# Key and value weights loaded beside the query blocks, first latents in four pieces ahead of the last query store, first two key blocks side by side

## Chip, core and metric

One core of a Trainium2 chip runs the whole program in one launch. The metric is the device time of that launch in microseconds (us); less is better. Engines are named as the profile does: PE is TensorE, PEld its weight loads, DVE is VectorE, ACT is ScalarE, POOL is GpSimd and SP is SyncE, which here only starts DMAs.

## What is computed

Eight batches of 100 tokens with 2048 features go through a cross-attention layer with 722 context rows a batch, a feed-forward layer with gated low ranks, a channel mask made from the 60 largest context values of each row, and a mixture layer. The change touches the first of these:

```python
q = (latents @ Wq.T)                       # latents: the layer-normalised x, 8 x 100 x 2048
hidden = concatenate([context, latents])   # 722 + 100 = 822 keys a batch
k = hidden @ Wk.T                          # 4 key heads of 96
v = hidden @ Wv.T
out = softmax(q k^T / sqrt(96)) v          # 16 heads, 4 to a key head
x = x + out @ Wo.T
# ... and later, of the same context: the 60 largest of 722 in each row,
# of which the first 100 columns are kept as a mask
```

## The kernel before

Every product is made of three fp16 products: a 32-bit operand is split into a high part (ACT copies it to fp16) and a low part (DVE or POOL takes the difference), and high times high, high times low and low times high are added up on PE.

The program has a phase of queries and then phases by batch. In the query phase twelve blocks of 128 query features (`QB` = 12) are computed, each 96 matmuls over 16 slices of the feature axis (`J` = 16). Blocks use two pairs of PSUM banks in turn. When a block is done, ACT and DVE evacuate it (`query_hi`, `query_lo`), and SP stores it to memory (`store_q`). In between ACT and DVE split the weights of the next block (`split_w`, `weight_lo`), and DVE works on the mask: `search(n)` makes n "levels" of a search for the 60th largest value, each two passes over 622 columns and some small steps. There are 320 levels in all (64 pairs of rows by 5), and tables say how many stand at which place: `QUERY_LEVELS` for the query phase (40), `COUNTS` for the batch phases (25 in the first). All engines run their lists in order.

Behind the query weights in SP's list, in the time of the last two query blocks, come the weights of keys and values, `wkv`, in eight parts (one part: two of the 16 slices). SP loads a part into the query weights' buffer `w32`, ACT makes its high part, DVE its low part. The layer-normalised x, `y`, has been stored to memory early on (`y_dram`), because the batch phases put context and latents side by side in `c16`, which lies over `y`. So nothing can be written to `c16` before PE has finished the last query block (`acc_done` at `ACC2`).

The first batch phase computes three key blocks of 128 features (`key_unit`, 16 units of six matmuls each, one for each slice), then seven value blocks. Units are numbered, three of them to a "slot" `k`, and ACT and DVE evacuate key blocks at the slots of `K_SLOT` (6, 11, 16). Key block 0 uses PSUM banks 2 and 3, block 1 banks 0 and 1, block 2 banks 2 and 3 again. A unit needs its slice of the context (loaded by `load_c` into a ring of five, split by ACT and then POOL for even slices, DVE for odd ones) and the latents' columns of that slice (`load_latents`).

In SP's list the order at the seam is: last query store, a context load for the search (`load_next_pairs`), the latents of all 16 slices in two DMAs, then the ring of context slices:

```python
store_q(QB - 1, 1)
load_next_pairs(None, QB - 1)
sp.wait_ge(y_stored, 32)
sp.wait_ge(acc_done, ACC2)
load_latents(0)
```

Of the kernel before, what the change touches and what calls it, by code (L numbers as in the profile page):

```python
# [22 lines left out]
ACT = mybir.ActivationFunctionType  # L23
# [41 lines left out]
def build(nc, a):  # L65
# [7 lines left out]
    with ctx:  # L73
# [43 lines left out]
        first, at = weights_and_norm("_1", region_c)  # L117
        (q_stage,), at = row(at, ("q_stage", [P, 2, 2, NT], F16))
# [68 lines left out]
        w_hi, w_lo = sem("w_hi"), sem("w_lo")  # L187
        acc_done = sem("acc_done")
# [7 lines left out]
        lat_loaded = sem("lat_loaded")  # L196
        k_moved = [sem(f"k_moved{m}") for m in range(KB)]
# [49 lines left out]
        N_KV = QB  # L247
        N_O = N_KV + J // 2
# [16 lines left out]
        K_SLOT = (6, 11, 16)  # L265
        V_SLOT = (24, 25, 29, 30, 30)
# [15 lines left out]
        def room_at(b, at, k):  # L282

            r = k % SC
            taken = 1.1 * (k in K_SLOT) + 0.6 * (k in V_SLOT)
# [8 lines left out]
        QUERY_LEVELS = (4,) * 9 + (2, 1, 1)  # L294
# [93 lines left out]
        def _(sp):  # L388
# [41 lines left out]
            def store_q(m, par):  # L430
                sp.wait_ge(acc_evac, m + 1)
                sp.dma_start(q_dram[:, bass.ds(m * P, P), :].rearrange("l p t -> p l t"),
                             q_stage[:, par, :, :]).then_inc(q_stored[par], 16)

            def query_moves(i):
                for par in range(2):
                    if i > 0:
                        load_next_pairs(None, 2 * i + par - 1)
                    sp.wait_ge(w_lo, 2 * i + par + 1)
                    load_block(a["wq"], 2 * i + 2 + par, par)  # L440
                    store_q(2 * i + par, par)

            query_moves(0)
            for l in range(2):
# [3 lines left out]
            for i in range(1, QB // 2 - 1):  # L448
                query_moves(i)
            for c in range(J // 2):  # L450
                if c == 0:
                    load_next_pairs(None, QB - 3)
                if c == 4:
                    store_q(QB - 2, 0)
                if c == 5:
                    load_next_pairs(None, QB - 2)
                sp.wait_ge(w_lo, N_KV + c - 1)
                sp.dma_start(w32[1][:, c % 2].rearrange("p j o -> p (j o)")[:, 0:4 * KD],
                             a["wkv"][c]).then_inc(w_loaded[c % 2], 16)
            store_q(QB - 1, 1)  # L460
            load_next_pairs(None, QB - 1)

# [4 lines left out]

# [1685 lines left out]
```

## Time and profile before

| | us |
|---|---|
| median of 3 runs | 2322.93 (2321.09 to 2323.62) |
| profiled execution, its own time | 2325.53 |
| span of the profile | 2323.7 |
| PE busy | 2041.1 |
| DVE busy | 1621.9 |
| ACT busy | 689.4 |
| POOL busy | 699.7 |

The span runs from the first to the last instruction of the profiled execution. Busy time counts instructions of an engine, and a wait belongs to the engine that stands still. Times in the rows further down are from the span's start.

### The profile page before, as it was taken

To read this page: it belongs to the slowest core of one execution; us is meant where nothing else is said; L and a number is where in the kernel's file an instruction comes from. 1 tells how busy PE (TensorE), PEld (TensorE's weight loads), DVE (VectorE), ACT (ScalarE), POOL (GpSimd) and SP (SyncE) were. 2 spreads that over 40 slices of the span, in tenths; PEclk is the share of its full clock that TensorE was granted. 3 is DMA by queue.
4 is the path that set the end of the run, shared out by engine and by line. 5 is a ranking of instruction groups with operands and counts; after the bars stand their busy time and mean duration, and the time that the engine had idled before them with its cause. 6 is when DMAs were issued, how large, how long until landed. Compare 5 with 4: busy or idle time off the path is not lost.

```text
span 2323.7 us, 33507 instructions
## 1 busy us (share of the span) xinstructions
PE 2041.1 (88%) x11772; PEld 1182.8 (51%) x11772; DVE 1621.9 (70%) x4314; ACT 689.4 (30%) x1399; POOL 699.7 (30%) x566
## 2 busy tenths in 40 slices
PE   2799699999999999999999999899796899993177
PEld 2355355555555555555555555455454455552023
DVE  4877677887887878978878688587356342226774
ACT  3311312323224223232242232233233111114670
POOL 5400011324224233242242332122233210015590
PEclk9999899999999999999999999999897999996587
DMA  5163544324125333342342223544332121110002
GB/s 239 53 219 132 183 150 124 93 66 142 53 68 151 71 77 114 82 135 68 70 140 70 76 87 65 173 167 128 118 134 65 47 114 60 54 54 0 1 0 114
DMA packets 140995, 229.88 MB, mean 99 GB/s; under 512 B 69250, under 2 KB 94082, under 8 KB 136322
## 3 DMA queue, kind: packets, MB, share of 16 engines
q1 hardware_dynamic: 136260, 220.04, 30.6%
q0 software_dynamic: 4608, 8.20, 1.4%
q8 instruction: 73, 1.20, 0.2%
q14 instruction: 54, 0.44, 0.1%
HBM read 191.89 MB, written 26.21 MB: 94 GB/s over the span
## 4 chain that ended last, share of the span: by engine, by line
PE 73%; DVE 14%; issue 4%; POOL 4%; DMA 2%; ACT 2%; DVEq 0%; SPq 0%; POOLq 0%; ACTq 0%
PE acc L1127 16%; PE acc L1086 16%; PE acc L1140 11%; PE acc L1241 8%; PE acc L1152 5%; PE stp L1199 4%; PE pvo L1214 4%; DVE over L1569 4%; PE sco L1179 2%; POOL acc_s L618 2%; POOL y L627 1%; DVE maps L1945 1%; PE sco L1225 1%; PE acc L1330 1%; POOL xc L742 1%
## 5 line engine op out<-in xcount | busy, mean ns | idle before, releaser
L1569 DVE TENSOR_SCALAR_CACHE_REDUCE over<-t,best 128x622 f16<-128x622 f32 x640 | 521.7, 852 | 0.9
L1086 PE MATMUL acc<-y,w 128*128 128x400 f16 x2688 | 462.4, 334 | 17.9 <-POOL y L627 15.8
L1127 PE MATMUL acc<-c,wkv 128*128 128x411 f16 x2304 | 429.5, 339 | 20.4 <-DMA c<-latent_split 20.4
L648 POOL TENSOR_TENSOR p<-p,p 128x400 f16<-128x400 f32 (+1 forms) x224 | 218.9, 977 | 675.0 <-ACT p L873 674.6
L1086 PEld LDWEIGHTS acc<-y,w 128*128 128x128 f16 x2688 | 262.3, 98 | 215.3 <-POOL y L627 17.5
L1140 PE MATMUL acc<-wkv,c 128*128 128x384 f16 (+1 forms) x1920 | 345.8, 333 | 0.0
L1127 PEld LDWEIGHTS acc<-c,wkv 128*128 128x128 f16 x2304 | 223.1, 98 | 199.5 <-issue 28.4
L871 ACT ACTIVATE p<-stp 128x400 f32<-128x400 f32 (+1 forms) x224 | 112.5, 502 | 649.8 <-PE stp L1199 647.0
L1140 PEld LDWEIGHTS acc<-wkv,c 128*128 128x128 f16 (+1 forms) x1920 | 189.2, 101 | 131.6 <-issue 18.9
L618 POOL TENSOR_TENSOR acc_s<-acc_s,x 128x800 f32<-128x800 f32 x48 | 92.2, 1920 | 349.0 <-DVE x L1821 260.3
L1661 DVE TENSOR_REDUCE head_max<-sco 100x1 f32<-100x822 f32 x128 | 129.3, 1010 | 73.2 <-PE sco L1179 72.7
L1506 DVE SCALAR_TENSOR_TENSOR w<-w,w 128x2048 f16<-128x2048 f32 x30 | 71.0, 2366 | 148.2 <-ACT w L786 148.2
L1214 PE MATMUL pvo<-p,v 128*97 128x400 f16 (+1 forms) x672 | 152.1, 335 | 0.0
L1698 DVE TENSOR_TENSOR c<-c,c 128x722 f16<-128x722 f32 x64 | 98.1, 1536 | 58.3 <-ACT c L864 58.0
L641 POOL TENSOR_TENSOR c<-c,c 128x722 f16<-128x722 f32 x64 | 109.3, 1717 | 85.6 <-ACT c L864 85.4
L1152 PE MATMUL acc<-wkv,c 128*128 128x384 f16 x768 | 128.6, 326 | 0.0
L670 POOL DMA_DIRECT2D crucial_mask<-m_stage x32 | 24.8, 776 | 332.2 <-DVE m_stage L1593 325.5
L864 ACT ACTIVATE c<-c 128x722 f16<-128x722 f32 x128 | 100.4, 806 | 46.2 <-DMA c<-ctx 37.1
L1241 PE MATMUL acc<-oT_a,w_a 128*128 128x400 f16 x576 | 104.9, 337 | 8.1 <-issue 4.9
L873 ACT ACTIVATE p<-stp 128x400 f16<-128x400 f32 (+1 forms) x224 | 111.3, 497 | 0.0
L1241 PE MATMUL acc<-oT,w_a 128*128 128x400 f16 x576 | 99.6, 337 | 11.2 <-DMA oT<-attended_split 11.2
L786 ACT ACTIVATE w<-w 128x2048 f16<-128x2048 f32 x30 | 57.1, 1905 | 167.2 <-PE acc L1086 149.9
(221 smaller groups left out, 2602.1 us busy)
## 6 DMA issues: line engine op xcount, KB each, us to landing
t<-ctx SPq DMA_DIRECT2D x64, 722.0 KB, 4.4
c<-ctx SPq DMA_DIRECT2D x128, 361.0 KB, 3.8
w_a<-wo SPq DMA_DIRECT2D x32, 768.0 KB, 4.4
w<-w SPq DMA_DIRECT2D x16, 1024.0 KB, 4.7
w<-wq SPq DMA_DIRECT2D x12, 1024.0 KB, 6.7
x<-x SPq DMA_DIRECT2D x5, 1600.0 KB, 10.9
latent_split<-y SPq DMA_DIRECT2D x2, 3200.0 KB, 16.0
c<-latent_split SPq DMA_DIRECT2D x16, 400.0 KB, 6.5
```

What stands on the lines that cost most here:

```text
L618: nc.gpsimd.tensor_tensor(acc_s[:, :], acc_s[:, :], blk(x, j), ALU.add).then_inc(sum_done, 1)
L648: nc.gpsimd.tensor_tensor(p16[0:w, k % 4, 1, :], p32[0:w, k % 2, :], p16[0:w, k % 4, 0, :], ALU.subtract).then_inc(plo_done, 1)
L871: nc.scalar.activation(p32[0:w, k % 2, :], stp[0:w, 0:GT], ACT.Exp, scale=SCALE).then_inc(exp_done, 1)
L873: nc.scalar.activation(p16[0:w, k % 4, 0, :], stp[0:w, 0:GT], ACT.Exp, scale=SCALE).then_inc(exp_done, 1)
L1086: mm = nc.tensor.matmul(acc[0:rows, bank + h, 0:NH_TOK], wb[:, l, j, :], rhs[:, j, r, half(h)], start=(j == 0 and l == 0 and r == 0), stop ...
L1127: mm = nc.tensor.matmul(acc[:, K_BANK[m] + h, 0:SH], wkv[:, l, j, m * P:(m + 1) * P], c16[:, r, j, half(h, SH)], start=(j == 0 and l == 0 ...
L1140: mm = nc.tensor.matmul(acc[0:w, V_BANK[n], 0:KD], c16[:, l, j, keys], wkv[:, r, j, KD:2 * KD], start=(j == 0 and (l, r) == (0, 0)), stop= ...
L1152: mm = nc.tensor.matmul(acc[0:w, V_BANK[n], 0:KD], c16[:, l, j, keys], wkv[:, r, j, KD:2 * KD], start=(j == 0 and (l, r) == (0, 0)), stop= ...
L1214: mm = nc.tensor.matmul(pvo[0:HD + 1, 0:GT], v16[0:w, l, c, kv, :], p16[0:w, k % 4, r, :], start=(c == 0 and (l, r) == (0, 0)), stop=(c == ...
L1241: mm = nc.tensor.matmul(acc[:, bank, 0:NH_TOK], wb[:, l, j, :], rhs[:, r, j, :], start=(j == 0 and (l, r) == (0, 0)), stop=(j == QB - 1 an ...
L1569: nc.vector.tensor_scalar(over[:, side, :], t32[:, 2 * (q % TR) + side, NQ:NC], lst[:, side, probe:probe + 1], None, ALU.is_gt, ALU.add, a ...
L1661: nc.vector.tensor_reduce(head_max[0:NQ, h:h + 1], sco[0:NQ, :, 0:SH], AX.XY, ALU.max)\
```

## The change

The parts of `wkv` get buffers of their own (`kv32`, laid over the layer norm's `xc` and `yt`, which are free by then) and semaphores of their own. SP loads part m - 2 in query block m, ACT and DVE split part m - 3 in block m, for m from 3 to 10. The levels of the query phase are dealt out anew (still 40). At the seam the latents of the first batch come in four pieces of four slices, two DMAs each, with one load of the context ring behind each piece, and the last query store comes after them. ACT evacuates the last query block after its first context slice. DVE's five memsets of constants stand between its context slices, no longer ahead of them. The loops of SP and ACT over query blocks are written out. In the first batch key blocks 0 and 1 are computed unit by unit in turn, block 1 one slice ahead, and both are evacuated at slot 11.

```diff
+        kv32 = [buf[:, :, :].rearrange("p a t -> p (a t)")[:, 0:4 * KD] for buf in first[5:7]]
...
+        K_FIRST = (11, 11, 16)
+        FIRST_KEYS = [(1, 0)] + [(m, j + m) for j in range(J - 1) for m in range(2)][:-1] + [(0, J - 1), (1, J - 1)]
...
-        QUERY_LEVELS = (4,) * 9 + (2, 1, 1)
+        QUERY_LEVELS = (4,) * 7 + (3, 3, 3, 3, 0)
...
+            def load_kv(c):
+
+                if c > 1:
+                    sp.wait_ge(kv_lo, c - 1)
+                sp.dma_start(kv32[c % 2], a["wkv"][c]).then_inc(kv_loaded[c % 2], 16)
...
+            def first_latents(g):
+                js = slice(4 * g, 4 * g + 4)
+                for l in range(2):
+                    sp.dma_start(c16[:, l, js, NC:NS], y_dram[l][:, js, 0:NQ]).then_inc(lat_first[g], 16)
+
             sp.wait_ge(y_stored, 32)
             sp.wait_ge(acc_done, ACC2)
-            load_latents(0)
+            for g in range(4):
+                first_latents(g)
+                load_c(g + CR)
+            store_q(QB - 1, 1)
+            for j in range(4, J):
+                load_c(j + CR)
+            load_next_pairs(None, QB - 2)
+            load_next_pairs(None, QB - 1)
...
+            for m in range(2, QB - 1):
+                split_w(m + 1, 1 - m % 2, 1, m)
+                act.wait_ge(q_stored[m % 2], m // 2 * 16)
+                query_hi(m, m % 2)
+                if 3 <= m < J // 2 + 3:
+                    kv_part_hi(m - 3)
...
             def key_unit(b, m, j):
-                if m == 0:
-                    if j == 0:
-                        pe.wait_ge(lat_loaded, b * 32 + 32)
-                        pe.wait_ge(w_lo, N_O)
+                if b == 0 and m < 2:
+                    pe.wait_ge(kv_lo, j // 2 + 1)
+                    pe.wait_ge(lat_first[j // 4], 32)
+                elif m == 0 and j == 0:
+                    pe.wait_ge(lat_loaded, b * 32)
+                if m == 0 or b == 0:
                     pe.wait_ge(*lo_part(b, j))
...
             def filler(b, u):
-                if u < K_UNITS:
+                if b == 0 and u < 2 * J:
+                    key_unit(b, *FIRST_KEYS[u])
+                elif u < K_UNITS:
...
+            for m in range(2, QB - 1):
                 weight_lo(m + 1, 1 - m % 2, 1)
                 query_lo(m, m % 2)
+                if 3 <= m < J // 2 + 3:
+                    kv_part_lo(m - 3)
                 search(QUERY_LEVELS[m])
```

Three places of the order of instructions, as the built programs have it. On SP, where the query phase ends (`q_split` is the query store, `w_1_68<-wkv` a part of the key and value weights, `t_99` a load for the search, `c_85<-latent_split` the latents, `c_98` the context ring), in the kernel before:

```order
L432 DMA q_split<-q_stage 128x2x800 [waits acc_evac]
L458 DMA w_1_68<-wkv 128x1536 [waits w_lo] x4
L432 DMA q_split<-q_stage 128x2x800 [waits acc_evac]
L458 DMA w_1_68<-wkv 128x1536 [waits w_lo] x4
L432 DMA q_split<-q_stage 128x2x800 [waits acc_evac]
L415 DMA t_99<-ctx 128x2x722 [waits topk_step]
L466 DMA c_85<-latent_split 128x16x100 [waits acc_done,y_stored]
L466 DMA c_85<-latent_split 128x16x100
L407 DMA c_98<-ctx 128x722 [waits c_lo_even,q_stored1,q_stored0]
L407 DMA c_98<-ctx 128x722 [waits c_lo_odd]
```

The same place on SP in the changed kernel:

```order
L437 DMA q_split<-q_stage 128x2x800 [waits acc_evac]
L420 DMA t_99<-ctx 128x2x722 [waits topk_step]
L437 DMA q_split<-q_stage 128x2x800 [waits acc_evac]
L474 DMA c_85<-latent_split 128x4x100 [waits acc_done,y_stored]
L474 DMA c_85<-latent_split 128x4x100
L412 DMA c_98<-ctx 128x722 [waits c_lo_even]
L474 DMA c_85<-latent_split 128x4x100 x2
L412 DMA c_98<-ctx 128x722 [waits c_lo_odd]
L474 DMA c_85<-latent_split 128x4x100 x2
L412 DMA c_98<-ctx 128x722 [waits c_lo_even]
L474 DMA c_85<-latent_split 128x4x100 x2
L412 DMA c_98<-ctx 128x722 [waits c_lo_odd]
```

The weights are gone from this place, the latents follow directly on the store of block 10, each piece with one context load behind it, and a search load and the last query store no longer stand ahead of them.

On DVE at the same place (`need` and `bad` end the last level of the query phase, `kT_even`, `kT_odd`, `v_89` and `neg_max` are memsets of constants, `c_85<-c_98` the low part of an odd context slice), in the kernel before:

```order
L1603 SCALAR_TENSOR_TENSOR need<-need,kept 128x16
L1606 SCALAR_TENSOR_TENSOR bad<-need,bad 128x16
L1764 MEMSET neg_max 128x50
L1764 MEMSET kT_even 4x3288
L1764 MEMSET kT_odd 4x3288
L1764 MEMSET v_89 128x28 x2
L1698 TENSOR_TENSOR c_85<-c_98,c_85 128x722 x8
L1569 TENSOR_SCALAR over,above<-t_99,best 128x622 x2
```

The same place on DVE in the changed kernel:

```order
L1618 SCALAR_TENSOR_TENSOR need<-need,kept 128x16
L1621 SCALAR_TENSOR_TENSOR bad<-need,bad 128x16
L1521 SCALAR_TENSOR_TENSOR q_stage<-acc,q_stage 128x800
L1709 TENSOR_TENSOR c_85<-c_98,c_85 128x722
L1720 MEMSET v_89 128x28
L1709 TENSOR_TENSOR c_85<-c_98,c_85 128x722
L1720 MEMSET v_89 128x28
L1709 TENSOR_TENSOR c_85<-c_98,c_85 128x722
L1720 MEMSET neg_max 128x50
L1709 TENSOR_TENSOR c_85<-c_98,c_85 128x722
L1720 MEMSET kT_even 4x3288
L1709 TENSOR_TENSOR c_85<-c_98,c_85 128x722
```

The evacuation of the last query block comes directly ahead of the first context slice, and a memset stands behind each of the first five slices.

On PE, where key blocks 0 and 1 end and key block 2 begins (a row with `x5` is the rest of a unit, `x95` the rest of a block), in the kernel before:

```order
L1127 MATMUL acc<-c_85,wkv 128x411 [waits c_lo_odd]
L1127 MATMUL acc<-c_85,wkv 128x411 x5
L1127 MATMUL acc<-c_85,wkv 128x411 [waits acc_evac]
L1127 MATMUL acc<-c_85,wkv 128x411 x95
L1127 MATMUL acc<-c_85,wkv 128x411 [waits acc_evac]
L1127 MATMUL acc<-c_85,wkv 128x411 x95
```

The same place on PE in the changed kernel:

```order
L1140 MATMUL acc<-c_85,wkv 128x411 [waits c_lo_odd,lat_first3,kv_lo]
L1140 MATMUL acc<-c_85,wkv 128x411 x5
L1140 MATMUL acc<-c_85,wkv 128x411 [waits acc_evac,c_lo_even]
L1140 MATMUL acc<-c_85,wkv 128x411 x5
L1140 MATMUL acc<-c_85,wkv 128x411 [waits c_lo_odd]
L1140 MATMUL acc<-c_85,wkv 128x411 x5
L1140 MATMUL acc<-c_85,wkv 128x411 [waits c_lo_even]
```

Before, block 1 stood between blocks 0 and 2, with 96 matmuls. Now the last unit of block 1 alone, six matmuls, stands between the end of block 0 and the wait with which block 2 begins.

## Rows read from the trace of the kernel before

**Rows 1.** Page, part 1: busy time, share, instructions of TensorE, its weight loads, VectorE.
```profile
PE 2041.1 (88%) x11772; PEld 1182.8 (51%) x11772; DVE 1621.9 (70%) x4314; ACT 689.4 (30%) x1399; POOL 699.7 (30%) x566
```

**Rows 2.** Waits of TensorE, whole span: total us, times, longest us.
```profile
PE sco L1179 <- DVE o L1686: 24.7, 13, 3.5
PE acc L1127 <- DMA c<-latent_split: 20.4, 1, 20.4
```

**Rows 3.** TensorE in time: start, us, work, idle before.
```profile
142.61 130.09 PE L1086 MATMUL acc<-y,w 128*128 128x400 f16 x768 [1.03 <-DVE w L1506]
293.09 53.56 PE L1127 MATMUL acc<-c,wkv 128*128 128x411 f16 x288 [20.39 <-DMA c<-latent_split]
```

**Rows 4.** Chain that ended last, 240 to 300 us: start, us, what.
```profile
278.24 1.76 DVE wkv L1506
...
280.90 1.57 DVE over L1569 x4
...
284.86 8.14 DMA c<-latent_split
```

**Rows 5.** Stretches: us, busy time by engine, granted clock, DMA share, GB/s.
```profile
274.00:275.00 1.00, 0.00 (x0) 0.00 (x0) 0.00 (x0) 1.00 (x1) 0.00 (x0) 0.93 0.80 319
...
298.00:299.00 1.00, 1.00 (x6) 0.40 (x4) 0.72 (x1) 0.00 (x0) 0.00 (x0) 0.63 1.01 396
```

**Rows 6.** SyncE issuing, 92 to 300 us: start, us, what.
```profile
284.24 4.33 SPq L466 DMA_DIRECT2D c<-latent_split  x2
```

**Rows 7.** Groups by line and shape, 0 to 420 us: count, busy us, mean ns.
```profile
L1506 DVE SCALAR_TENSOR_TENSOR w<-w,w 128x2048 f16<-128x2048 f32 x12 | 28.4, 2365 | 7.6 <-ACT w L786 7.6
...
L1506 DVE SCALAR_TENSOR_TENSOR wkv<-w,wkv 128x1536 f16<-128x1536 f32 x8 | 14.1, 1756 | 13.5 <-ACT wkv L825 13.5
...
L825 ACT ACTIVATE wkv<-w 128x1536 f16<-128x1536 f32 x8 | 11.9, 1483 | 22.7 <-DMA w<-wkv 22.7
...
L1506 DVE SCALAR_TENSOR_TENSOR q_stage<-acc,q_stage 128x800 f16<-128x800 f32 x12 | 11.9, 991 | 24.2 <-ACT q_stage L804 24.2
...
L864 ACT ACTIVATE c<-c 128x722 f16<-128x722 f32 x32 | 25.0, 804 | 23.7 <-DMA c<-ctx 19.1 <-PE acc L1152 4.1
...
L641 POOL TENSOR_TENSOR c<-c,c 128x722 f16<-128x722 f32 x16 | 27.2, 1708 | 30.4 <-ACT c L864 30.3
...
L1698 DVE TENSOR_TENSOR c<-c,c 128x722 f16<-128x722 f32 x16 | 19.8, 1245 | 15.4 <-ACT c L864 15.4
...
L1764 DVE MEMSET kT_even<- 4x3288 f16 x1 | 2.8, 2798 | 0.7 <-issue 0.7
...
L1506 DVE SCALAR_TENSOR_TENSOR k_stage<-acc,k_stage 128x822 f16<-128x822 f32 x3 | 3.0, 1015 | 6.8 <-ACT k_stage L842 6.8
...
L842 ACT ACTIVATE k_stage<-acc 128x822 f16<-128x822 f32 x3 | 2.6, 856 | 37.5 <-PE acc L1127 37.5
```

**Rows 8.** VectorE in time, 140 to 175 us: start, us, work.
```profile
142.54 0.99 DVE L1506 SCALAR_TENSOR_TENSOR q_stage<-acc,q_stage 128x800 f16<-128x800 f32 x1
...
153.51 2.27 DVE L1506 SCALAR_TENSOR_TENSOR w<-w,w 128x2048 f16<-128x2048 f32 x1
```

**Rows 9.** VectorE in two stretches: us, busy, granted clock, DMA share, GB/s.
```profile
124.80:141.00 16.20, 11.71 (x46) 1.00 1.04 372
158.40:174.70 16.30, 13.08 (x46) 1.00 0.22 74
```

**Rows 10.** Page, part 6: DMA issues, KB each, median us from issue to landing.
```profile
c<-ctx SPq DMA_DIRECT2D x128, 361.0 KB, 3.8
...
c<-latent_split SPq DMA_DIRECT2D x16, 400.0 KB, 6.5
```

**Rows 11.** DMA issues of the whole span, the nearest smaller piece.
```profile
kT_even<-k_stage SPq DMA_DIRECT2D x8, 102.8 KB, 3.2
```

**Rows 12.** Timeline, 292 to 312 us: the first block loaded, the last low part.
```profile
293.94 0.81 ACT L864 ACTIVATE c<-c 128x722 f16<-128x722 f32 x1 [11.54 <-DMA c<-ctx]
...
307.53 1.18 DVE L1698 TENSOR_TENSOR c<-c,c 128x722 f16<-128x722 f32 x1 [1.01 <-ACT c L864]
```

More of the change, by code:

```diff
@@ L196, in build @@
         lat_loaded = sem("lat_loaded")
+        lat_first = [sem(f"lat_first{n}") for n in range(4)]
         k_moved = [sem(f"k_moved{m}") for m in range(KB)]
@@ L246, in build @@
         ACC5 = ACC4 + 1 + J
[L247 to L248 removed]
+        N_O = QB
         N_OB = N_O + J
@@ L284, in room_at @@
             r = k % SC
-            taken = 1.1 * (k in K_SLOT) + 0.6 * (k in V_SLOT)
+            taken = 1.1 * (K_FIRST if b == 0 else K_SLOT).count(k) + 0.6 * (k in V_SLOT)
             if at is None:
@@ L447, in _ @@
                 sp.dma_start(y_dram[l], y[:, :, l, :]).then_inc(y_stored, 16)
[L448 to L461, printed above, removed]
+            for m in range(2, QB - 1):
+                query_moves(m)
             def load_latents(b):
@@ L491, in load_queries @@
                         .then_inc(q_loaded, 16)
-            for par in range(2):
-                sp.wait_ge(q_stored[par], QB // 2 * 16)
             def loads(b, at, odd):
-                for j in range(J if at is None else 0):
-                    load_c(b * J + j + CR)
                 for k in range(LAST):
@@ L888, in phase2 @@
                 if at is None:
-                    for j in range(J):
+                    context_hi(b, 0)
+                    act.wait_ge(q_stored[1], 16 * (QB // 2 - 1))
+                    query_hi(QB - 1, 1)
+                    for j in range(1, J):
                         context_hi(b, j)
@@ L904, in phase2 @@
                             context_hi(b, j)
-                    if b is not None and k in K_SLOT:
-                        key_hi(b, K_SLOT.index(k))
+                    for m in range(KB if b is not None else 0):
+                        if k == (K_FIRST if b == 0 else K_SLOT)[m]:
+                            key_hi(b, m)
                     if b is not None:
@@ L1703, in phase2 @@
                 if at is None:
+                    query_lo(QB - 1, 1)
+                    search(QUERY_LEVELS[QB - 1])
                     for j in range(1, J, 2):
                         context_lo_odd(b, j)
+                        for t, value in KEPT_ROWS[j // 2:j // 2 + 1]:
+                            nc.vector.memset(t, value).then_inc(set_done, 1)
+                    dve.wait_ge(set_done, 8)
                 for k in range(LAST):
@@ L1731, in phase2 @@
                         value_lo(at, SC - 1)
-                    if b is not None and k in K_SLOT:
-                        key_lo(b, K_SLOT.index(k))
+                    for m in range(KB if b is not None else 0):
+                        if k == (K_FIRST if b == 0 else K_SLOT)[m]:
+                            key_lo(b, m)
                     if b is not None:
```

79 lines of the change are left out of this document (32 added, 47 removed).

## The prediction

> **What bounds the kernel now.** I read the page's first part, the waits of TensorE, TensorE in time, the chain and then the queues at the seam. PE is busy for 88% of the span [rows 1], so time is gained where PE stands still or runs at its lower clock. One wait of 20.4 us is for the latents, once [rows 2]. In time it lies between the last query block, which ends at 142.61 + 130.09 = 272.70, and the first key block at 293.09 [rows 3]. The chain says what fills it: the last part of the key and value weights on DVE at 278.24, search levels after the evacuation of the last query block (280.90), and the latents, 8.14 us from their issue to their landing [rows 4]. So PE's wait is mostly SP's list: the latents may start when PE ends at 272.70, and their first DMA is issued at 284.24 [rows 6]. The stand has a second price. The granted clock falls in the stretch 274 to 275 (0.93 of full, so most of it at 2.4 GHz and the end at 1.2), and only in 298 to 299 (0.63) does it come back [rows 5]. 0.63 means the lower level until about 298.7, so PE works 5.6 us at half speed after 293.09, a loss of 2.8 us. The three key blocks take 53.56 us with it [rows 3], hence 16.9 us a block and 1.06 us a unit at the upper level.
>
> **The change, part by part.** Call PE's end of the last query block E (272.70).
>
> *The wait at the seam.* Two things must come after E before the first unit: the high and low part of context slice 0, ACT 0.80 and POOL 1.71 us [rows 7], with handovers about 2.7 us; and the first piece of latents. SP now stands at that wait with nothing ahead of it, and 100 KB instead of 400 KB go in each DMA. No row shows a 100 KB piece of runs this short. From below, 102.8 KB of keys land 3.2 us after issue [rows 11]; from above, 400 KB of latents take 6.5 us [rows 10]. The longer DMAs' difference, 6.5 - 3.2 = 3.3 us for 300 KB, makes some 1.1 us for 100 KB, so most of 3.2 us does not scale with size. The second DMA of the pair is issued behind the first, by its share of 4.33 us for two of 400 KB [rows 6] about half a microsecond later (2.2 us each, a quarter of it). I take 3.2 + 0.6 + 0.2 for the wait itself = 4.0 us, near the lower end, since the queue is empty then. Bounds for the wait: 3.0 to 8.1 (as before from issue to landing). Gain: 20.4 - 4.0 = 16.4 us.
>
> The Trainium skill's page "DMA: Bandwidth & Descriptors", section "Anatomy of one DMA", puts a fixed part of about 2.0 us on every DMA and the bytes at 436 GB/s on top, which speaks against cutting two DMAs into eight; rows 10 and 11 agree with a fixed part (2.1 us by the step above). By the page alone a piece of 100 KB would land 2.2 us after its issue, an estimate, and the sum below would come out at 2307.5.
>
> The later pieces are covered. Each is issued behind a context load that waits for a low part, at about E + 3, E + 4.5 and E + 6, and lands some 4 us on. PE needs slice 4 after eight units, over 8 us of its work, slice 8 after sixteen. If that cover went, each piece would cost its 4 us.
>
> *The clock.* Before, the clock fell 2.2 us into the stand, so a stand of 4 us should see it fall too, and I find nothing that shortens the slow start by much. I take 2.5 us instead of 2.8; bounds 0 and 2.8. Gain 0.3 us.
>
> *Key blocks side by side.* Each slice now feeds two units, 2.1 us of PE. Context arrives faster: in the kernel before, ACT takes up the first slice that was loaded at the seam at 293.94 and DVE ends the last low part at 307.53 + 1.18 = 308.71 [rows 12], 14.8 us for eleven slices, 1.3 each. So PE does not starve. But block 2 uses the banks of block 0, and only one unit of block 1 (1.06 us) is left to hide the evacuation of block 0, where a whole block of 16.9 us did before. The least that PE waits is ACT 0.86 + DVE 1.02 [rows 7] + handovers 0.3 - 1.06 = 1.1 us. More if DVE is late: seven search levels now lie ahead of that evacuation. Four levels take 153.51 - 142.54 - 0.99 = 10.0 us [rows 8], so seven take 17.5. DVE begins them when the last low part is made. The first load of the ring is issued at E + 2.7 and lands 3.8 us later [rows 10], from there 14.8 us as above, and 2 us for the pieces of latents in between and the two long memsets (2.8 us each [rows 7]), which now lie among the slices: E + 23.3, levels done at E + 40.8, evacuation done at E + 41.9. PE ends block 1 at E + 4.0 + 2 x 16.9 + 2.5 = E + 40.3. I take a wait of 2.0 us; bounds 1.1 and 6 (DVE later by 4). Loss 2.0 us. With a wait this short the clock may or may not fall; I take 0.3, bounds 0 and 2.8 as at the seam.
>
> *Weights beside the query blocks.* Eight times ACT 1.48 and DVE 1.76 us [rows 7] move into blocks of 16.26 us (130.09 / 8 [rows 3]). DVE's list for a block with four levels: evacuation 0.99, weights' part 1.76 with 0.6 of waiting for ACT (1.48 - 0.99 and a handover), levels 10.0, low part of the next query weights 2.37 = 15.7 us. That is covered by 0.5 us a block in blocks with four levels and 3 us in those with three; PE has one block more in hand because the banks alternate. Without cover each microsecond over would count once a block. The DMAs (768 KB more a block) meet a share of 1.04 between 124.8 and 141.0, and 0.22 from 158.4 to 174.7 [rows 9]; in the full stretch the part stands behind the weights that PE needs next. The first search loads keep their place, the last comes some 13 us later than before and DVE needs it only after five levels. Cost: 0.
>
> *Written-out loops, the moved store, the memsets.* The store's data are needed at slot 16; the memsets go on DVE time counted above. 0.
>
> Sum: -16.4 - 0.3 + 2.0 + 0.3 = -14.4 us. The profiled execution took 2325.53 by its own time, so 2311.1; it stands 2.6 us above the median of the runs, which gives **2308.5 us**.
>
> Does the gain stay? From E on DVE has the same 25 levels in the batch phase and the same 40 before, and it too begins its context slices earlier: at once behind the evacuation of the last query block, where search levels and two memsets of 2.8 us stood between, and that evacuation is itself no longer late. The two engines that pace each other are moved by nearly the same amount, so I expect nothing to be taken back.
>
> **Rivals.**
> *A. The pieces are no faster than the whole.* If the first pair, with the ring's loads behind it, lands as late as before (8.1 us [rows 4]), the seam gains 12.3: 2312.6. For it: runs as short as in the big DMAs. Against: 3.2 us for 102.8 KB.
> *B. DVE is late at block 2.* Slices end at E + 27 rather than 23, PE waits 6 us and the clock falls once more (2.8 us): 4.0 + 2.5 = 6.5 us worse, 2315.0. For it: the memsets and the loads on one ring.
> *C. All goes well.* Stand of 3.0, no slow start, a wait of 1.1: 4.7 us better, 2303.8. Against: a stand of 3.0 is still longer than the 2.2 us at which the clock fell.
> *D. The gain is given back.* PE already waits 24.7 us in 13 pieces for DVE's part of the attention [rows 2]; if DVE, not PE, paces the batches, these grow and the time is about 2322.9. Against: DVE moves too.
> *E. Slower.* ACT's list holds the part of the weights ahead of the next query weights; if each load comes late, query weights, DVE's list and PE are late with it. A part that nothing hides costs its load (3.8 us by a context load of half its size [rows 10]) and ACT's 1.48, less 0.5 of cover: 4.8 us a block, 38 in eight, less the block in hand (16.3). 22 us lost against 14.4 gained give 2330.6. It decides from 3.8 us a block ((14.4 + 16.3) / 8). Against: 15.7 of 16.26 us, and loads one block ahead.
>
> **How the numbers follow.** Forecast 0.60 (its own range 2306 to 2311), A 0.12, B 0.12, C 0.08, D 0.05, E 0.03. The range 2304.0 to 2315.0 takes in the forecast, A, B and half of C, and leaves out about 0.12. 0.2% of the time, 4.6 us, is about what a measurement of this kernel can tell from no change. Faster by more: forecast, A, B and C, 0.92. Within it: D, 0.05. Slower: E, 0.03.
>
> **What the changed profile would show.** Right: one stand of PE of 3 to 5 us at the first key unit, ended by the latents or POOL's low part; a second of 1 to 3 us at the 33rd unit, ended by DVE's `k_stage`; query blocks of 16.26 us still; the parts of the weights on DVE between 143 and 262; 24.7 us of waits for DVE in later batches little changed. Wrong: PE waiting inside the query blocks (E), a first piece landing over 6 us after its issue (A), more than 4 us at the 33rd unit (B), or later waits that grow by what the seam gives (D).

## The result, and the profile after

The changed kernel takes 2310.55 us, median of 5 runs (2309.3 to 2312.08), against 2322.64 us of the kernel before (5 runs): a ratio of 0.9949, 95% interval 0.9934 to 0.9964. It was run twice more, with the experiments: 2307.92 against 2322.07 (0.9935, 0.9919 to 0.9951) and 2309.03 against 2323.41 (0.9936, 0.9921 to 0.995). So the gain is 12.1, 14.2 and 14.4 us. The forecast was a gain of 14.4 us and a time of 2308.5, and 2310.55 lies inside its range of 2304.0 to 2315.0. The way there was not the one forecast, as the profile shows. Its execution has a span of 2308.7 us and a time of 2310.55.

The page's first part, as [rows 1]:
```profile
PE 2038.7 (88%) x11772; PEld 1181.1 (51%) x11772; DVE 1626.8 (70%) x4314; ACT 689.3 (30%) x1399; POOL 697.0 (30%) x566
```
TensorE's waits over the whole span, as [rows 2] (total us, times, longest us):
```profile
PE sco L1194 <- DVE o L1697: 24.7, 13, 3.5
...
PE acc L1140 <- DVE k_stage L1521: 6.7, 1, 6.7
...
PE acc L1140 <- DMA c<-latent_split: 3.5, 1, 3.5
```
The 20.4 us for the latents have become 3.5, and there is a new wait of 6.7 us for VectorE's evacuation of a key block. The 24.7 us in 13 pieces stand as before: the later batches' waits for VectorE have not grown.

TensorE in time, as [rows 3] (start, us, work, idle before and its releaser):
```profile
141.98 32.65 PE L1097 MATMUL acc<-y,w 128*128 128x400 f16 x192 [0.43 <-DVE w L1521]
174.92 32.65 PE L1097 MATMUL acc<-y,w 128*128 128x400 f16 x192 [0.28 <-DVE w L1521]
...
276.35 33.90 PE L1140 MATMUL acc<-c,wkv 128*128 128x411 f16 x192 [3.46 <-DMA c<-latent_split]
316.96 19.63 PE L1140 MATMUL acc<-c,wkv 128*128 128x411 f16 x96 [6.71 <-DVE k_stage L1521]
336.43 3.74 PE L1153 MATMUL acc<-wkv,c 128*128 128x384 f16 x22
```
Two query blocks with weights beside them take 32.65 us, 16.3 us a block as before, with idle times of 0.43 us or less ahead of them, and the last block ends at 276.35 - 3.46 = 272.89, where it ended at 272.70 before. The two key blocks side by side take 33.90 us, which is full speed; the third takes 19.63 where the same 96 matmuls take 17.05 at full speed (in the runs below). The first value unit starts at 336.43; in the trace of before it started at 346.49.

Stretches, as [rows 5] (us, busy time of the five engines, granted clock, DMA share, GB/s):
```profile
274.00:275.00 1.00, 0.00 (x0) 0.00 (x0) 0.42 (x1) 1.00 (x2) 1.00 (x1) 1.00 0.82 133
...
298.00:299.00 1.00, 1.00 (x7) 0.54 (x6) 1.00 (x2) 0.00 (x0) 0.00 (x0) 1.00 1.23 338
...
316.00:317.00 1.00, 0.04 (x1) 0.07 (x2) 1.00 (x2) 0.00 (x0) 0.00 (x0) 0.50 0.00 0
321.00:322.00 1.00, 1.00 (x4) 0.45 (x3) 0.93 (x5) 0.00 (x0) 0.00 (x0) 0.50 0.65 215
```
The granted clock stays at its upper level (2.4 GHz) through the seam and falls to the lower (1.2 GHz) in the wait at block 2; TensorE then works at the lower clock until past 322. From the start of block 2 to the first value unit are 336.43 - 316.96 = 19.47 us, against 16.88 us at full clock (331.66 - 314.78 in a later run), so this costs 2.6 us.

SyncE issuing at the seam, as [rows 6], and VectorE behind it, as [rows 12]:
```profile
272.97 0.92 SPq L474 DMA_DIRECT2D c<-latent_split  x2
...
277.35 0.98 SPq L474 DMA_DIRECT2D c<-latent_split  x2
...
278.92 2.67 SPq L474 DMA_DIRECT2D c<-latent_split  x2
```
```profile
294.54 3.91 DVE L1709 TENSOR_TENSOR c<-c,c 128x722 f16<-128x722 f32 x3
298.38 0.85 DVE L1584 TENSOR_SCALAR_CACHE_REDUCE over<-t,best 128x622 f16<-128x622 f32 x1
...
315.81 1.00 DVE L1521 SCALAR_TENSOR_TENSOR k_stage<-acc,k_stage 128x822 f16<-128x822 f32 x1
```
The first pair of pieces is issued 0.1 us after TensorE's end, 11.3 us earlier than before. VectorE's last context slice ends at 298.4; seven search levels then take 17.4 us (298.38 to 315.81), and only behind them stands the evacuation that TensorE has been waiting for since 276.35 + 33.90 = 310.25. The fourth pair of pieces took 2.67 us to issue.

The landing of the latents (x count, KB each, median us from issue), as [rows 10]:
```profile
c<-latent_split SPq DMA_DIRECT2D x14, 400.0 KB, 6.7
...
c<-latent_split SPq DMA_DIRECT2D x8, 100.0 KB, 4.1
```
A quarter of the bytes lands in 4.1 us instead of 6.7, as a median of eight with context loads between the pairs on the same ring. The Trainium skill ("DMA: Bandwidth & Descriptors", "Anatomy of one DMA") gives its fixed part and its rate for DMAs issued by GpSimd. Carried over to these, which SyncE issues, as the prediction did, they make 2.2 us of a piece, an estimate; the median here is 4.1, and the measurement decides.

At the first value unit the profile of after is 10.1 us ahead, at the end 15.0. The other 4.9 us came later and mostly from the clock: from the first value unit on, TensorE loses 44.5 us by work at the lower level in the profile of after and 48.3 in that of before (half the time worked there), while its waits differ by 1.0 us in sum. One wait of 3.00 us for VectorE stands in both traces at the same work, with full clock behind it after the change (first row: the changed kernel) and the lower level for part of the time before (second row); the granted clock is the third figure from the end.
```profile
505.00:520.00 15.00, 12.00 (x72) 6.76 (x71) 13.92 (x51) 2.72 (x6) 2.19 (x3) 1.00 0.00 0
```
```profile
515.00:530.00 15.00, 12.00 (x55) 6.23 (x54) 13.11 (x49) 2.66 (x6) 1.31 (x2) 0.77 0.00 0
```
So one pair of profiles doesn't give the gain to better than some 5 us, and the intervals of the ratios are 3.5 us to either side. The experiments are therefore read at one place: from the end of the last query block (E, the first key unit's start less its wait) to the first value unit.

### The profile page after: what moved, and what is told of

It is laid out like the page before. It is cut to its first block, busy times and chain, and to the rows that moved or that the text cites. A ratio compares the mean times of both kernels' runs of the same rounds, so it can differ in the third digit from the quotient of the medians.

```text
span 2308.7 us, 33517 instructions
## 1 busy us (share of the span) xinstructions
PE 2038.7 (88%) x11772; PEld 1181.1 (51%) x11772; DVE 1626.8 (70%) x4314; ACT 689.3 (30%) x1399; POOL 697.0 (30%) x566
## 4 chain that ended last, share of the span: by engine, by line
PE 72%; DVE 15%; issue 4%; POOL 4%; ACT 2%; DMA 1%; SPq 1%; DVEq 0%; POOLq 0%; ACTq 0%
PE acc L1097 16%; PE acc L1140 15%; PE acc L1153 11%; PE acc L1256 8%; PE acc L1165 5%; DVE over L1584 5%; PE stp L1214 4%; PE pvo L1229 4%; PE sco L1194 2%; POOL acc_s L631 2%; POOL y L640 1%; DVE maps L1957 1%; PE sco L1240 1%; PE acc L1345 1%; PE pvo L1066 1%
## 5 line engine op out<-in xcount | busy, mean ns | idle before, releaser
L1153 PE MATMUL acc<-wkv,c 128*128 128x384 f16 (+1 forms) x1920 | 339.0, 328 | 0.0
L1709 DVE TENSOR_TENSOR c<-c,c 128x722 f16<-128x722 f32 x64 | 101.9, 1595 | 56.7 <-ACT c L871 56.2
```

What stands on the lines that cost most here:

```text
L1153: mm = nc.tensor.matmul(acc[0:w, V_BANK[n], 0:KD], c16[:, l, j, keys], wkv[:, r, j, KD:2 * KD], start=(j == 0 and (l, r) == (0, 0)), stop= ...
```

## The experiments

The table has the wait at the seam, the waits inside the first block and the wait at block 2, from each profile in time; the time from E to the first value unit; what of it is left beyond these waits and three blocks at full clock (3 x 16.88 = 50.6 us), most of it the lower clock; and median and ratio of the timed runs. All times are in us.

| kernel | seam | inside | block 2 | rest | E to value | median | ratio (95%) |
|---|---|---|---|---|---|---|---|
| before | 20.39 | 0 | 0 | 2.8 | 73.8 | 2322.6 | 1 |
| changed | 3.46 | 0 | 6.71 | 2.7 | 63.5 | 2310.55 | 0.9949 (0.9934 to 0.9964) |
| changed again | 3.31 | 0 | 3.55 | 1.6 | 59.1 | 2307.92 | 0.9935 (0.9919 to 0.9951) |
| changed, third | 3.24 | 0 | 6.05 | 3.0 | 62.9 | 2309.03 | 0.9936 (0.9921 to 0.995) |
| weights alone | 11.66 | 0 | 0 | 1.5 | 63.8 | 2313.57 | 0.9953 (0.994 to 0.9966) |
| latents whole | 6.73 | 0 | 1.03 | 2.5 | 60.9 | 2310.79 | 0.9946 (0.9933 to 0.9959) |
| keys in turn | 3.38 | 4.0 | 0 | 2.3 | 60.3 | 2311.82 | 0.9943 (0.993 to 0.9956) |
| in turn, memsets behind | 3.25 | 2.1 | 0 | 2.3 | 58.3 | 2308.38 | 0.994 (0.9923 to 0.9957) |
| levels from slot 11 | 3.35 | 0 | 1.10 | 1.6 | 56.7 | 2314.58 | 0.9955 (0.9942 to 0.9969) |
| levels from slot 7 | 3.38 | 0 | 1.03 | 0.1 | 55.2 | 2306.5 | 0.9927 (0.9911 to 0.9944) |
| slot 7, latents whole | 6.72 | 0 | 1.03 | 2.1 | 60.5 | 2308.85 | 0.9941 (0.9923 to 0.996) |
| own banks | 3.30 | 0 | 0 | 1.7 | 55.6 | 2303.3 | 0.992 (0.9905 to 0.9935) |
| own banks, latents whole | 6.74 | 0 | 0 | 1.7 | 59.1 | 2307.23 | 0.9929 (0.9913 to 0.9946) |

**The first group: which edit is worth what.** The theory was that VectorE's levels stand between its slices and the evacuation and make the wait at block 2.

*Levels of the first batch from slot 11 on.*
```diff
-                return (3.2 if k < SLOTS else 2.1) - taken - (k >= SLOTS - SC and r in PEAK_AT) if 5 <= k < 33 else 0
+                return (3.2 if k < SLOTS else 2.1) - taken - (k >= SLOTS - SC and r in PEAK_AT) if 11 <= k < 33 else 0
```


> The routing levels of the first batch may only start at slot 11 of its first stage (they could from slot 5), so that VectorE's evacuation of the first key block no longer stands behind seven levels. All else is the changed kernel. Theory (the wait of 6.7 us at block 2 is VectorE's seven levels of 17.4 us standing between its last context slice and the evacuation): the evacuation comes right behind the slices, the wait at block 2 is at most 2 us, and the clock's fall there costs less than the 2.7 us it cost; first value unit 5 to 8 us earlier, 2303 to 2306 us. Rival 1 (the wait is for TensorE's own end of block 0 and the handover, not for the levels): the wait stays above 5 us and the time within 1.5 us of the changed kernel. Rival 2 (the levels pressed into later slots make TensorE wait for VectorE there): the wait goes, first value unit is as early as the theory says, but waits for VectorE between the first value unit and the end of the batch grow by as much, 2309 to 2312 us.

TensorE in time, and later in the batch:
```profile
312.11 17.05 PE L1140 MATMUL acc<-c,wkv 128*128 128x411 f16 x96 [1.10 <-DVE k_stage L1521]
329.00 14.79 PE L1153 MATMUL acc<-wkv,c 128*128 128x384 f16 x90
...
349.69 0.55 PE L1194 MATMUL sco<-kT_even,q_even 96*100 96x411 f16 x2 [2.62 <-DVE head_max L1672]
```
The wait falls to 1.10 us and block 2 runs at full clock, so the levels ahead of the evacuation are what TensorE waited for. But VectorE stood idle for 13.9 us before that evacuation, and the levels were missing later: the stage from the first value unit to the first attention unit took 61.65 us instead of 56.55, with new waits for VectorE and a fall of the clock, and the stage after it 98.29 instead of 94.68. The time is that of rival 2, 2.6 us above its bound: 5.1 and 3.6 us, 8.7 in all, are given back.

*Keys in turn.*
```diff
-        K_FIRST = (11, 11, 16)
-        FIRST_KEYS = [(1, 0)] + [(m, j + m) for j in range(J - 1) for m in range(2)][:-1] + [(0, J - 1), (1, J - 1)]
+        K_FIRST = K_SLOT
+        FIRST_KEYS = [(m, j) for m in range(2) for j in range(J)]
```


> The first two key blocks one after the other (block 0, then block 1), with the key blocks' slots as in the other batches; the weights, the latent pieces and the order of the loads stay as changed. Theory (VectorE's slices and levels pace this place, and the two blocks side by side only move the wait from the slices to the end of the two blocks): TensorE follows the context slices one by one in block 0 with short waits of 5 to 8 us in sum, no wait at block 1 or at block 2, first value unit within 2 us of the changed kernel's 336.4 us, 2308.5 to 2312 us. Rival 1 (side by side is what covers the late slices): the waits on slices cost 10 us or more with a slow clock, 2314 to 2318 us. Rival 2 (side by side is a loss, the wait at block 2 being its price): the first value unit is 3 us or more earlier, 2304 to 2307.5 us.

```profile
276.03 10.27 PE L1140 MATMUL acc<-c,wkv 128*128 128x411 f16 x48 [3.38 <-DMA c<-latent_split]
288.06 1.21 PE L1140 MATMUL acc<-c,wkv 128*128 128x411 f16 x6 [1.76 <-POOL c L654]
...
293.92 39.20 PE L1140 MATMUL acc<-c,wkv 128*128 128x411 f16 x222 [1.63 <-DVE c L1709]
```
TensorE follows the slices with 4.0 us of short waits, less than the theory's 5 to 8, and then runs through, past both evacuations. E to value is 60.3 us, between the changed kernel's three. The first value unit is 3.5 us earlier than in the first profile of the changed kernel, as rival 2 had it, but 1.3 us later than in its second; it is outside the theory's 2 us of the first, and the time is within the theory's. So side by side neither gained nor lost: it traded short waits on slices for one at block 2.

*The weights alone.* The latents whole behind the last query store and the search loads, context behind them, the last query block's evacuation on ScalarE ahead of the slices, the memsets ahead of the slices, keys in turn. The levels of the query phase stay dealt as in the changed kernel, with none behind the last query block where one stood before.
```diff
+            store_q(QB - 1, 1)
+            load_next_pairs(None, QB - 2)
+            load_next_pairs(None, QB - 1)
             sp.wait_ge(y_stored, 32)
             sp.wait_ge(acc_done, ACC2)
-            for g in range(4):
-                first_latents(g)
-                load_c(g + CR)
-            store_q(QB - 1, 1)
-            for j in range(4, J):
+            for l in range(2):
+                sp.dma_start(c16[:, l, :, NC:NS], y_dram[l][:, :, 0:NQ]).then_inc(lat_first[0], 16)
+            for j in range(J):
                 load_c(j + CR)
...
```


> Of the change only the key and value weights beside the query blocks: the last query store, the whole latents, the context loads, the memsets ahead of the slices and the key blocks in turn stand as in the kernel before. Theory (the wait of 20.4 us at the seam had three parts: the weights' splits on VectorE and ScalarE, the store's way through the ring, and the latents with the slices behind them; without the first the latents still wait for the last query block's evacuation and its store): the seam wait is 10 to 13 us instead of 20.4 with the slow clock behind it as before, 2313 to 2316 us. Rival 1 (the weights were not in the chain, the latents behind the store were): the wait stays above 18 us, 2321 to 2324 us. Rival 2 (the weights were all of it): the wait falls below 6 us, 2307 to 2310 us.

```profile
284.34 52.31 PE L1138 MATMUL acc<-c,wkv 128*128 128x411 f16 x288 [11.66 <-DMA c<-latent_split]
336.48 8.78 PE L1151 MATMUL acc<-wkv,c 128*128 128x384 f16 x53
```
11.66 us at the seam and 2313.57 us, as the theory said: the wait is 8.7 us shorter, and the query blocks pay nothing (E at 272.68). The 8.7 us need not all be the weights. SyncE's last query store, search load and latents, before and with the weights alone:
```profile
280.93 0.38 SPq L432 DMA_DIRECT2D q_split<-q_stage  x1
283.75 0.38 SPq L415 DMA_DIRECT2D t<-ctx  x1
284.24 4.33 SPq L466 DMA_DIRECT2D c<-latent_split  x2
```
```profile
274.77 0.37 SPq L437 DMA_DIRECT2D q_split<-q_stage  x1
275.18 0.47 SPq L420 DMA_DIRECT2D t<-ctx  x1
275.76 3.86 SPq L482 DMA_DIRECT2D c<-latent_split  x2
```
The store comes 6.2 us earlier, since VectorE's evacuation no longer stands behind parts of the weights. Another 2.4 us come between store and search load: before, that load waited for a search level behind the evacuation (280.90 to 283.73 in the chain), and the new table has none there. No run separates the two.

E to value falls from 73.8 to 63.8 us with this step. All other edits together take another 8.2 us from the seam, but E to value is still 63.5, 59.1 and 62.9 us in the changed kernel: 1.9 us on the mean are left, and the intervals of the ratios don't tell the changed kernel from the weights alone.

*Latents whole, at the early place.*
```diff
+            for l in range(2):
+                sp.dma_start(c16[:, l, :, NC:NS], y_dram[l][:, :, 0:NQ]).then_inc(lat_first[0], 16)
             for g in range(4):
-                first_latents(g)
                 load_c(g + CR)
...
-                    pe.wait_ge(lat_first[j // 4], 32)
+                    pe.wait_ge(lat_first[0], 32)
```


> The latents as two whole transfers at the same early place instead of eight pieces, the context loads right behind; the rest as changed. Theory (VectorE, not the latents' landing, paces the stretch up to block 2, so TensorE's start may come later for nothing): the first key unit is 3 to 5 us later than 276.35 us, with the clock falling at the seam perhaps, and the wait at block 2 smaller by as much; the context slices are no later; first value unit within 1.5 us of 336.4 us, 2309 to 2312 us. Rival 1 (the pieces are worth what they save at the seam): first value unit 4 us or more later, 2314 to 2316 us. Rival 2 (eight small transfers ahead of the context loads made the slices late): the slices end 2 us or more earlier, and the first value unit with them, 2306 to 2308.5 us.

```profile
279.61 36.24 PE L1141 MATMUL acc<-c,wkv 128*128 128x411 f16 x192 [6.73 <-DMA c<-latent_split]
316.88 17.05 PE L1141 MATMUL acc<-c,wkv 128*128 128x411 f16 x96 [1.03 <-DVE k_stage L1522]
```
The start is 3.3 us later, the wait at block 2 smaller by 5.7, and the time the theory's. The slices did end 2 us earlier than in the first profile of the changed kernel, as rival 2 said, and the first value unit came 2.7 us earlier (333.8, outside the theory's place). But the slices of the changed kernel itself end 25.6, 23.7 and 24.7 us after E in its three profiles, against 23.5 here, so the difference may be scatter.

**The second group: can VectorE's list be balanced?** The changed kernel stands beside it once more, without an edit.

> The changed kernel once more, for the same runs of the kernel before. Theory (the two waits, 3.4 us at the seam and 6.7 us at block 2, are set by the program; where the clock falls behind a wait is not): the same waits within 0.3 us, the first value unit between 333.7 and 337.5 us by where the clock falls, the time 2308 to 2313 us. Rival (the clock's places are set by the program too): the same slow stretches at the same places as in its first profile, full clock at the seam and 6.8 us of slow clock at block 2, first value unit at 336.4 us.

> The first batch's routing levels from slot 7 on: five levels stand ahead of the first two key blocks' evacuation (seven in the changed kernel, none in the run with slot 11), and the others have two slots more to lie in than in that run. Theory (five levels of 2.49 us from 298.4 us end at 310.9 us, just when TensorE has done the two blocks and ScalarE its half of the evacuation, and 20 levels fit the rest of the stage): wait at block 2 between 1 and 2.5 us, first value unit 328 to 331 us, no wait for VectorE above 1 us between it and the first batch's end, 2302 to 2306 us where the clock's falls elsewhere are like those of the changed kernel's first profile, up to 2309 us where they are not. Rival (VectorE's work of the first batch has no slack, so levels that come later are paid later): waits of 2 us or more in the value stage, 2309 to 2313 us.

```diff
-                return (3.2 if k < SLOTS else 2.1) - taken - (k >= SLOTS - SC and r in PEAK_AT) if 5 <= k < 33 else 0
+                return (3.2 if k < SLOTS else 2.1) - taken - (k >= SLOTS - SC and r in PEAK_AT) if 7 <= k < 33 else 0
```
The changed kernel again, and the levels from slot 7:
```profile
275.87 35.36 PE L1140 MATMUL acc<-c,wkv 128*128 128x411 f16 x192 [3.31 <-DMA c<-latent_split]
314.78 17.04 PE L1140 MATMUL acc<-c,wkv 128*128 128x411 f16 x96 [3.55 <-DVE k_stage L1521]
331.66 13.65 PE L1153 MATMUL acc<-wkv,c 128*128 128x384 f16 x83
```
```profile
276.10 33.90 PE L1140 MATMUL acc<-c,wkv 128*128 128x411 f16 x192 [3.38 <-DMA c<-latent_split]
311.03 17.05 PE L1140 MATMUL acc<-c,wkv 128*128 128x411 f16 x96 [1.03 <-DVE k_stage L1521]
327.91 14.79 PE L1153 MATMUL acc<-wkv,c 128*128 128x384 f16 x90
```
The changed kernel's second profile misses what I expected of block 2 and of the first value unit: the wait at the seam is the same, but the clock fell there (the two blocks take 35.36 us, 1.5 more), the slices ended at 296.3, and the wait at block 2 was 3.55 us with full clock behind it. Nor is it the rival's: the clock fell elsewhere. The balanced version has a wait of 1.03 us and no new wait over 1 us up to the batch's end; its first value unit, at 327.9 just ahead of my 328, is 3.8 to 8.5 us ahead of the changed kernel's three. The wait of 1.03 us is what remains when VectorE is in time: the prediction's least wait was 1.1, and 1.03 to 1.10 were measured in four versions. The median of the balanced version, inside the wider of my two bounds, is only 1.4 us below that of the changed kernel beside it, and the intervals overlap: faster at this place, not shown as faster in the time.

*Slot 7 and latents whole*, the two edits shown above together:

> As the run before (levels from slot 7), with the latents as two whole transfers at the early place. Theory (with the evacuation no longer late, TensorE's start sets the end of the three key blocks, and the pieces are worth what they gain at the seam): first key unit 3.3 us later, first value unit 2 to 4 us later than with the pieces, time 2 to 4 us more than there. Rival (VectorE or the loads still pace the stretch): first value unit within 1 us of that with the pieces.

The first key unit comes at 279.15 and the first value unit at 332.96, 5.1 us later than with the pieces and more than my 2 to 4: 3.1 from the start, 2.0 from a clock that fell at the longer wait. The time is 2.35 us more, with intervals that overlap. So at this place the pieces are worth something as soon as VectorE is not late; in the time it is not shown.

*In turn, memsets behind.* On top of the edit of keys in turn:
```diff
-                        for t, value in KEPT_ROWS[j // 2:j // 2 + 1]:
-                            nc.vector.memset(t, value).then_inc(set_done, 1)
+                    for t, value in KEPT_ROWS:
+                        nc.vector.memset(t, value).then_inc(set_done, 1)
                     dve.wait_ge(set_done, 8)
```


> The keys in turn as in the earlier run, with VectorE's five memsets behind its context slices instead of among them. Theory (TensorE's 4.0 us of waits on slices in block 0 of that run are the two memsets of 2.80 us that stand ahead of slices): the waits fall to 1.5 us or less, first value unit 2.5 us earlier than its 332.95 us or more where the clock is the same, 2306 to 2310 us. Rival 1 (the slices wait for the context loads, not for VectorE): the waits stay at 3 us or more, first value unit 332 to 334 us. Rival 2 (the memsets, now in one block of 7 us, make the evacuation of block 0 late): a wait at block 1 or 2 appears.

The waits on slices fall from 4.0 to 2.1 us, between the theory's and rival 1's: about half were the memsets, the rest were slices not yet there. The first value unit is at 330.58, 2.4 us earlier, and no wait appears at block 1 or 2.

**The third group: take away the bank.** The changed kernel runs a third time beside two others. In these, key block 2 of the first batch goes into the two banks of the scores, which nothing uses there, so that it waits for nobody's evacuation, with all seven levels in their place (ScalarE's and VectorE's evacuations take the same `key_place`):
```diff
+        def key_place(b, m):
+            return sco if b == 0 and m == 2 else acc[:, K_BANK[m]:K_BANK[m] + 2]
...
-                    if m == 2:
+                    if b == 0 and m == 2:
+                        pass
+                    elif m == 2:
                         pe.wait_ge(acc_evac, ACC2 + b * PER_B + 1)
...
-                                acc[:, K_BANK[m] + h, 0:SH], wkv[:, l, j, m * P:(m + 1) * P], c16[:, r, j, half(h, SH)],
+                                key_place(b, m)[:, h, 0:SH], wkv[:, l, j, m * P:(m + 1) * P], c16[:, r, j, half(h, SH)],
...
```


> The changed kernel a third time, beside the runs below and for the scatter of its own profile. Theory (the issue of the fourth pair of latent pieces, 2.67 us in the first profile against 0.98 to 1.34 us in the five others with pieces, was an odd one): it takes 0.9 to 1.4 us, the context slices end 23 to 25 us after the last query block, and the wait at block 2 is 3 to 5.5 us, longer when the clock stays up at the seam. Rival (it comes and goes): 2 us or more again and a wait above 6 us. Time 2307 to 2311 us.

> The changed kernel with the first batch's key block 2 in the two banks of the scores, which nothing uses before the first attention; the seven levels stay where they are. So block 2 no longer needs block 0's evacuation. Theory (the wait at block 2 is only the wait for a bank): no wait there, first value unit 50.6 us after the first key unit at full clock (326.5 to 329 us), and no new wait in the value stage; time 2 to 5 us less than the changed kernel run beside it, 2304 to 2307 us. Rival 1 (what waited at block 2 waits one step later, since VectorE is as late as before): a wait of 2 us or more at the first value units or at the first scores, time within 1 us of the changed kernel. Rival 2 (TensorE ahead of VectorE by 4 us more only moves the waits for VectorE in the later batches): the first value unit is early, and by 600 us the difference is gone.

> As the run before, with the latents as two whole transfers at the early place instead of eight pieces. Theory (with no bank to wait for, TensorE's start alone sets the end of the key blocks, so the pieces are worth what they gain at the seam): first key unit 3.3 us later, and the first value unit 3 to 5.5 us later than with the pieces, by the clock; time 2 to 5 us more. Rival (the slices or a later engine pace the stretch): less than 1 us between the two at the first value unit.

The changed kernel a third time, then the own banks in time and in the waits of the whole span:
```profile
275.87 33.90 PE L1140 MATMUL acc<-c,wkv 128*128 128x411 f16 x192 [3.24 <-DMA c<-latent_split]
315.82 19.91 PE L1140 MATMUL acc<-c,wkv 128*128 128x411 f16 x96 [6.05 <-DVE k_stage L1521]
```
```profile
275.92 35.56 PE L1146 MATMUL acc<-c,wkv 128*128 128x411 f16 x192 [3.30 <-DMA c<-latent_split]
311.32 17.05 PE L1146 MATMUL sco<-c,wkv 128*128 128x411 f16 x96
328.21 14.79 PE L1159 MATMUL acc<-wkv,c 128*128 128x384 f16 x90
```
```profile
PE sco L1200 <- DVE o L1703: 24.7, 13, 3.5
```
In the third profile the fourth pair took 1.19 us to issue and the slices ended 24.7 us after E, as the theory said, yet the wait was 6.05 us, above my 5.5. So that odd issue was not its main cause. What the three have in common: with the clock up at the seam TensorE is done at 310.25 or 309.77 and waits over 6 us, and the clock falls at block 2; with the clock down it is done at 311.23 and waits 3.55. Of the 2.5 us between the third profile and the second, 1.5 are TensorE's earlier end and 1.0 VectorE's later evacuation, both counted from E.

With own banks there is no bracket at block 2, the three blocks run through, and E to value is 55.6 us though the clock fell at the seam (1.7 us). The waits for VectorE later are the same 24.7 us in 13 pieces, and the first value unit's lead of 7.4 us over the third profile of the changed kernel has grown to 8.4 at 604 us, by the clock, so rivals 1 and 2 both fall. 2303.3 us is 5.7 below the changed kernel beside it and a little better than expected: the lowest median here, with runs of 2302.01 to 2307.66 against 2305.26 to 2313.82 (the ratios' intervals still overlap). The profile of the changed kernel beside it is of its slowest run, 2313.82 us, so the 11 us between the two spans overstate the gain.

With own banks and the latents whole:
```profile
279.06 35.60 PE L1147 MATMUL acc<-c,wkv 128*128 128x411 f16 x192 [6.74 <-DMA c<-latent_split]
...
331.38 14.79 PE L1160 MATMUL acc<-wkv,c 128*128 128x384 f16 x90
```
The whole latents cost 3.2 us at the first value unit (331.38 against 328.21) and 3.9 in the median, as expected.

The Trainium skill ("Perfetto Trace Analysis", "Matmuls") says that independent groups of matmuls should go round different PSUM banks, so that one's evacuation lies beside the next one's matmuls. These runs agree: the changed kernel, which comes back to block 0's banks six matmuls behind that block, waits 3.55 to 6.71 us; with own banks, or with all of block 1 between (keys in turn), the wait is gone.

## Why the prediction was right, and where not

- **Weights beside the query blocks, cost 0.** Right: E is 272.3 to 272.9 in all profiles, and VectorE's parts of the weights stand between 143.9 and 260.7 us, as forecast.
- **The wait at the seam, 4.0 us.** 3.24 to 3.46 measured; a little better than said. Without the pieces it is 6.7, with the weights alone 11.7: 20.4 falls by 8.7, 4.9 and 3.3 us in three steps. The first step holds the search level too, as said above. In the second the latents are issued 2.8 us earlier and land some 2 us faster; that step also moves memsets and key order.
- **The clock at the seam, 2.5 us.** Between 0 (twice) and 1.5 in the three profiles of the changed kernel. The prediction's "a stand of 4 us should see it fall too" held for waits of 3.24 to 3.46 us in only 5 of 8 profiles.
- **The wait at block 2, 2.0 us, with 0.3 for the clock: the term that was mis-sized.** Measured were 6.71, 3.55 and 6.05 us, and 2.6, 0 and 2.9 for the clock; two of the three waits lie outside the bounds of 1.1 to 6. The mechanism stood in the text: seven levels, 17.5 us forecast and 17.4 measured, ahead of block 0's evacuation. But the bounds let only VectorE move. TensorE was forecast to end block 1 at E + 40.3 and ended it at E + 37.4, 38.7 and 37.1; what it gained at the seam and by the clock was waited off here. Block 2 was forecast for E + 42.3 and began at E + 44.1, 42.2 and 43.2. So 2.9, 1.6 and 3.2 us of the miss are TensorE being early, and 1.8, -0.1 and 0.9 VectorE being late, with slices that ended 25.6, 23.7 and 24.7 us after E instead of 23.3. Levels from slot 7 shorten VectorE's part and own banks take the wait away; in both the early start then counts.
- **The sum.** From E to the first value unit the forecast has 4.0 + 2.5 + 50.7 + 2.0 + 0.3 = 59.5 us. In the first profile 0.5 and 2.5 were better, 4.7 and 2.3 worse: 63.5 measured. The second came to 59.1, with 0.7, 1.0 and 0.3 better and 1.6 worse at block 2. So the total held in part by luck: the forecast's errors cancel, as TensorE's start and its wait for VectorE are two ends of one sum, and they cancel in full in one profile of three. That the timed gains of 14.2 and 14.4 us meet the forecast's 14.4 is also luck in part, since the clock elsewhere moves one execution by some 5 us.
- **Whether the gain stays.** Right: 24.7 us in 13 pieces after as before.
- **Rivals.** B's wait at block 2 happened in two of three profiles, without B's slow start at the seam, hence less than its 2315. D and E did not: the waits in the attention and the query blocks are unchanged. A falls with the seam's 3.3 us; C had the seam right and falls with block 2's 3.55 to 6.71.

What stays open: why the clock falls at a wait of 3.3 us in one execution and not in another, why one issue of a pair of pieces took 2.67 us, and how much of the seam's first step the moved search level is worth; no run here varies any of these by itself.

## What to carry to other kernels

When a stall of one engine is removed, follow the next thing it needs from the engine beside it, and ask where in that engine's list it stands: here 8.2 us won at the seam shrank to 1.9 at the first value unit, mostly because seven pieces of deferrable work stood ahead of one evacuation. Work that may wait can be moved behind it, but only by so much as the later slots have room for (two slots were free, six cost 8.7 us); an unused bank took the wait away without touching the list. A wait for another engine is the difference of two times, so both ends belong in its bounds. And where the places at which the clock falls move the time by more than an edit does, read the edit at its place, over several profiles.

## What was not expected of the hardware

- With waits of 3.24 to 3.46 us at the seam, the granted clock was at the lower level at the seam or in the first key block in 5 of 8 profiles (the changed kernel's second, levels from slot 11, both with keys in turn, own banks) and stayed up in 3; 3.25 us saw it fall and 3.46 did not. At block 2 it didn't fall at waits of 1.03 to 3.55 us (five profiles), and did at 6.05 and 6.71 us.
- SyncE's issue of the fourth pair of pieces took 0.98 to 1.34 us in seven profiles and 2.67 us in one, with nothing changed ahead of it; the loads behind it came 1.3 to 1.7 us later.
